# Attention, output product, second norm, gate logits and softmax in one block of a graph network with experts

**Profiler page.** How to read it: one execution, slowest core, us unless ns; L and a number is a source line. 1 busy time by engine, 2 the same in 40 slices (tenths; PEclk the granted TensorE clock), 3 DMA queues, 4 the chain that set the end, 5 groups by cost and what they waited for, 6 DMA issues and landing times. The chain is left out here.

```text
span 1793.5 us, 24649 instructions
## 1 busy us (share of the span) xinstructions
PE 1386.6 (77%) x7824; PEld 1244.1 (69%) x7825; DVE 1140.8 (64%) x1775; ACT 500.1 (28%) x851; POOL 287.3 (16%) x279
## 2 busy tenths in 40 slices
PE   2779975367896956999999992999976156988885
PEld 1337732247685956999999992899974045888784
DVE  7776553359999955898998972333323885445442
ACT  2122322211120122554545433322202101334221
POOL 2000000127261000000000001200000401445453
PEclk9569965579897987999999996899996555999997
DMA  5000003633331369621222206611103312566744
GB/s 146 14 22 30 25 32 96 179 109 101 99 115 46 104 149 203 160 73 55 71 77 65 56 22 185 193 52 52 53 28 112 106 37 85 134 148 146 185 87 91
DMA packets 79566, 167.74 MB, mean 94 GB/s; under 512 B 14660, under 2 KB 42334, under 8 KB 78005
## 3 DMA queue, kind: packets, MB, share of 16 engines
q1 hardware_dynamic: 56391, 116.91, 23.1%
q0 software_dynamic: 7040, 25.17, 7.0%
q10 hardware_dynamic: 16074, 24.86, 5.0%
HBM read 114.56 MB, written 52.35 MB: 93 GB/s over the span
## 5 line engine op out<-in xcount | busy, mean ns | idle before, releaser
L1091 PE MATMUL at_acc<-at_h,at_q 125*125 (+1 forms) x2400 | 397.0, 329 | 37.6 <-DVE at_q L1037 37.6
L1091 PEld LDWEIGHTS at_acc<-at_h,at_q 125*125 125x125 f32 x2400 | 396.2, 189 | 38.4 <-issue 38.4
L803 DVE CUSTOM_DVE_ANT_0 pj_junk<-pj_as_bc,far 125x1250 bf16<-125x1250 f32 x120 | 220.3, 1899 | 20.0 <-DMA pj_as_bc<-as_dram 20.0
L1022 DVE SCALAR_TENSOR_TENSOR at_x<-at_d_bc,src_score 125x1250 f32<-125x1250 f32 x120 | 181.6, 1514 | 43.9 <-DMA at_cntt<-cntt_dram 23.1
L978 ACT ACTIVATE at_x<-at_x,src_score 125x1250 f32<-125x1250 f32 x120 | 158.1, 1338 | 147.0 <-DVE at_x L1022 146.9
L1037 DVE SCALAR_TENSOR_TENSOR at_q<-at_x,at_cntt 125x1250 f32<-125x1250 f32 x120 | 174.3, 1454 | 4.6 <-ACT at_x L978 4.6
L326 PE MATMUL ps_c<-b1h,a1h 125*128 x476 | 114.0, 369 | 25.9 <-issue 18.3
L1143 POOL TENSOR_TENSOR mx_w_lo<-mx_w,mx_w_hi 128x768 fp32r<-128x768 f32 x9 | 18.3, 2038 | 571.4 <-ACT mx_w_hi L1191 571.4
L326 PEld LDWEIGHTS ps_c<-b1h,a1h 125*128 x476 | 47.6, 104 | 88.4 <-issue 54.0
L1260 PE MATMUL mx_acc<-mx_w_hi,mx_emb_hi 128*125 128x384 f32 x360 | 94.9, 345 | 2.5 <-DVE mx_emb_lo L1211 1.4
L476 DVE TENSOR_TENSOR b1h<-cols,col_t 125x1256 f16 x119 | 95.9, 805 | 0.0
(11 more groups left out here) (291 smaller groups left out, 2576.5 us busy)
## 6 DMA issues: line engine op xcount, KB each, us to landing
ex_w<-in_w_dram SPq DMA_DIRECT2D x16, 1152.0 KB, 6.7
at_d_bc<-dd_dram SPq DMA_DIRECT2D x12, 1093.8 KB
h_dram<-pj_ht ACTq DMA_DIRECT2D x30, 337.8 KB
agg_dram<-at_agg SPq DMA_DIRECT2D x12, 840.0 KB
mx_a_in<-agg_dram ACTq DMA_DIRECT2D x30, 336.0 KB
pj_w<-in_W_dram SPq DMA_DIRECT2D x18, 384.0 KB, 4.6
mx_w<-in_W_out_dram SPq DMA_DIRECT2D x18, 384.0 KB, 3.6
at_h<-h_dram SPq DMA_DIRECT2D x2, 3377.5 KB
```

Of the source, the lines that this page charges most:

```text
L803: dve.tensor_tensor_reduce(out=junk[:, j % 2, :], in0=as_bc[:, h % 2, :], in1=far[:, j, :], scale=1.0, scalar=-3e38, op0=ALU.add, op1=ALU.max,
L1022: dve.scalar_tensor_tensor(out=x[:, i % XB, :], in0=d_bc[:, k, 0, :], scalar=src_flat[:, bass.ds(at, 1)], in1=d_bc[:, k, 1, :], op0=ALU.ad ...
L1091: last = pe.matmul(acc[:, b, o * CH:(o + 1) * CH], q[:, i % QB, j * P:(j + 1) * P], hs, start=(i == 0 and o == 0), stop=(i == NT - 1), ski ...
```

**Old kernel.**

| what | value |
|---|---|
| median of three runs | 1791.86 us |
| the profiled execution's own time | 1795.28 us |
| its span | 1793.5 us |
| TensorE (PE) busy | 1386.6 us, 77% |
| VectorE (DVE) busy | 1140.8 us, 64% |
| ScalarE (ACT) busy | 500.1 us, 28% |
| GpSimd (POOL) busy | 287.3 us, 16% |
| granted TensorE clock, mean | 0.852 |

**Computes.**

```python
def gat_conv(x, src, dst, W, a_src, a_dst, b):      # 3 layers, H = 4 heads, C = 192
    ...
    p = jnp.exp(e - m[dst]); s = segment_sum(p, dst)
    alpha = p / (s[dst] + 1e-16)
    out = segment_sum(alpha[:, :, None] * h[src], dst)
    return out.reshape(N, H * C) + b                 # N = 1250 nodes, H * C = 768
...
node_emb = jnp.concatenate([relu(gat_conv(...)) for each layer], axis=1)   # 1250 x 2304
x = x + relu(node_emb @ W_out + b_out)               # W_out 2304 x 768
xf = layernorm(x)
scores = softmax(xf @ gate_weight.T)                 # 8 experts
vals, idx = top_k(scores.T.reshape(-1), 2500)        # the pairs of expert and node taken
...                                                  # h = gelu(xf @ w1 + b1); y = h @ w2 + b2
x = x + sum over experts of gate * y
```

**Patch.**

`attend` and `mix` become one function and one block, `attend_mix`, which also does the second norm, the gate logits and the softmax, tile by tile, and `experts` starts at the search. The buffers `x` and `q` are four each instead of five. The first seven chunks of the output matrix are split during head 10 (ScalarE the high part, VectorE the low part), the others by VectorE alone after attention. The aggregates of the last two heads stay in SBUF. The turning of the next tile is spread over the chunks of a product. The gate logits are a plain float32 product with a turned gate matrix that small strided loads bring. The low half of the split of the output matrix leaves GpSimd.

```diff
-    QB = 5
-    XB = 5
+    QB = 4
+    XB = 4
+    RING = 3
+    EARLY = 7
+    KEPT = 2 * C
+    READ = L * D - KEPT
+    SLOTS = 4
+    TURN_AT = (1, 3, 5, 7, 9)
+    LOGITS_AT = 11
...
@block.sync
+                for c in range(RING):
+                    load_w(c)
+                sp.dma_start(bout[:, :], bout_dram...broadcast_to([P, D])).then_inc(consts_in, 16)
+                sp.dma_start(bias[:, :], b_dram.rearrange("(c p) -> p c", p=128), ...).then_inc(consts_in, 16)
+                for c in range(KD):
+                    sp.dma_start(gw_t[:, c, :], gw_dram[:, c * 128:(c + 1) * 128].rearrange("e p -> p e"), ...
+                                 ).then_inc(consts_in, 16)
                 with sp.Fori(0, LAST) as g:
                     for k in range(2):
                         sp.wait_ge(x_made, g * (2 * NT) + (k * NT + NT))
                         load_d(g + 1, k)
                         store(g, k)
+                for c in range(RING, RING + 2):
+                    load_w(c)
                 for k in range(2):
-                    store(LAST, k)
+                    sp.wait_ge(agg_stored[k], LANDED * (LAST + 1))
+                load_a(0)
+                for c in range(RING + 2, EARLY + RING):
+                    load_w(c)
+                sp.wait_ge(x_made, HEADS * NT)
+                sp.wait_ge(turned, NG5)
+                load_a(1)
+                for t in range(2):
+                    load_x(t)
+                for c in range(EARLY + RING, KM):
+                    load_w(c)
+                for t in range(NT):
+                    if t + 2 < NT:
+                        sp.wait_ge(turned, (t + 2) * NG5)
+                        load_a(t + 2)
+                        if t + 2 >= BANKS:
+                            sp.wait_ge(turned, (2 * (t + 2 - BANKS) + 2) * NG5)
+                        load_x(t + 2)
+                    store_xn(t)
...
@block.scalar
+                head(LAST, 0, True, split_weights)       # w_high(0..6) between the exponentials
+                head(LAST, 1, False, relu_first)         # relu(0, 0..2)
+                for n in range(3, NG5):
+                    relu(0, n)
+                for t in range(NT):
+                    if t + 1 < NT:
+                        relu(t + 1, 0)
+                        relu(t + 1, 1)
+                    if t:
+                        root(t - 1)
+                    if t + 1 < NT:
+                        for n in range(2, NG5):
+                            relu(t + 1, n)
+                    if t:
+                        keep_xt(t - 1)
+                root(NT - 1)
+                keep_xt(NT - 1)
+                act.wait_ge(shifted, 1)
+                act.activation(sc[:, :, :], sc[:, :, :], ACT.Exp).then_inc(sc_exped, 1)
...
@block.vector
+                def w_both(c):
+                    dve.wait_ge(w_loaded[c % RING], 16 * (c // RING + 1))
+                    dve.tensor_copy(w_split[:, c, 0, :], w[:, c % RING, :]).then_inc(w_hi_made, 1)
+                    w_low(c)
...
+                head(LAST, 0, True, split_weights)       # w_low(0..6) after weigh(3..9)
                 head(LAST, 1, False)
+                split(0, 0)
+                w_both(EARLY)
+                split(0, 1)
+                for c in range(EARLY + 1, KM):
+                    w_both(c)
+                for t in range(NT):
+                    if t:
+                        add(t - 1)
+                        normalise(t - 1)
+                    if t + 1 < NT:
+                        for part in range(2):
+                            split(t + 1, part)
+                add(NT - 1)
+                normalise(NT - 1)
+                dve.wait_ge(lg_made, NT)
+                ...                                      # maximum, difference, sum, reciprocal, product
...
@block.tensor
+                def multiply(t):
+                    k = t % 2
+                    for c in range(KM):
+                        if t + 1 < NT and c in TURN_AT:
+                            turn_group(t + 1, TURN_AT.index(c))
+                        if t >= 2 and c == LOGITS_AT:
+                            logits(t - 2)
+                        if c in (0, 12):
+                            pe.wait_ge(emb_made, 2 * t + (c // 12 + 1))
+                        if c == 0 and t:
+                            pe.wait_ge(biased, t)
+                        if t == 0:
+                            pe.wait_ge(w_lo_made, c + 1)
+                        for e_part, w_part in ((emb_hi, 0), (emb_hi, 1), (emb_lo, 0)):
+                            for o in range(2):
+                                last = pe.matmul(mac[:, o, 0:384], e_part[:, k, c, 0:P], ...)
+                    last.then_inc(mixed, 1)
+                    if t:
+                        turn_normed(t - 1)
...
+                two_heads(LAST)                          # with turn_group(0, 0..2) at i = 3, 4, 5 of the last head
+                pe.wait_ge(agg_made, (HEADS + 1) * BANKS)
+                pe.wait_ge(consts_in, 32 + 16 * KD)
+                for n in range(3, NG5):
+                    turn_group(0, n)
+                for t in range(NT):
+                    multiply(t)
+                logits(NT - 2)
+                turn_normed(NT - 1)
+                logits(NT - 1)
```

More of the change, by code:

```diff
@@ L889, in _, with attend_mix @@
                 turn_dd(L - 1)
-def attend(nc, sem, h_dram, cntt_dram, dd_dram, src_score, src_score2, agg_dram):
+EX = 8
+HD = 384
+KH = HD // 128
+TAKEN = 2 * N
+PLACES = 10
+DIGITS = 7
+ROUNDS = PLACES + 1
+TT = 128
+GN = 2 * TT
+LIMITS = N // GN + 1
+FILLED = N - N // TT * TT
+SL = 2 * (TAKEN // GN + EX + 2)
+NOBODY = 4096
+def attend_mix(nc, sem, h_dram, cntt_dram, dd_dram, src_score, src_score2, agg_dram, ident, b_dram, w_dram, bout_dram,
+               x_dram, gw_dram, xn_dram, sc):
     HEADS = L * H
-    QB = 5
-    XB = 5
+    QB = 4
+    XB = 4
@@ L900, in attend @@
     LEAD = 2
     PIECES = ((0, 1), (1, 4), (4, NT))
+    KM = L * D // 128
+    RING = 3
+    EARLY = 7
+    KEPT = 2 * C
+    READ = L * D - KEPT
+    GROUPS = tuple((a, min(4, KM - a)) for a in range(0, KM, 4))
+    NG5 = len(GROUPS)
+    SLOTS = 4
+    TURN_AT = (1, 3, 5, 7, 9)
+    BANKS = NT // 2
+    ROOM = 194304
+    base = nc.sbuf_base + (-nc.sbuf_base) % 32
+    LOGITS_AT = 11
     with ExitStack() as ctx:
+        ctx.enter_context(nc.sbuf_tensor("am_room", [128, ROOM // 4], F32))
+        at = lambda name, shape, dt, offset: nc.alloc_sbuf_tensor_at(name, shape, dt, offset=base + offset)
@@ new lines, in attend_mix @@
+        h_sb = at("at_h", [P, L * NT * H, CH], F32, 30720)
+        cntt = at("at_cntt", [P, NT, N], U16, 123360)
+        x = [at(f"at_x{k}", [P, N], F32, (10016, 148384, 153408, 158432)[k]) for k in range(XB)]
+        q = at("at_q", [P, QB, N], F32, 163456)
+        r = at("mx_r", [128, KM, P], F32, 30720)
+        a_in = at("mx_a_in", [P, READ], F32, 39744)
+        w_split = at("mx_w_split", [128, KM, 2, D], F32R, 47424)
+        emb_hi = at("mx_emb_hi", [128, 2, KM, P + 1], F32R, 158016)
@@ L925, in attend, with slot_of @@
         agg_stored = [sem("at_agg_stored0"), sem("at_agg_stored1")]
+        w_loaded = [sem(f"mx_w_loaded{c}") for c in range(RING)]
+        consts_in = sem("mx_consts_in")
+        w_hi_made = sem("mx_w_hi_made")
+        w_lo_made = sem("mx_w_lo_made")
+        a_loaded = sem("mx_a_loaded")
+        x_loaded = [sem("mx_x_loaded0"), sem("mx_x_loaded1")]
+        turned = sem("mx_turned")
+        r_made = sem("mx_r_made")
+        emb_hi_made = sem("mx_emb_hi_made")
+        emb_made = sem("mx_emb_made")
+        mixed = sem("mx_mixed")
+        biased = sem("mx_biased")
+        x2_made = sem("mx_x2_made")
+        lstep = sem("mx_lstep")
+        var_made = sem("mx_var_made")
+        rooted = sem("mx_rooted")
+        normed = sem("mx_normed")
+        xn_stored = [sem("mx_xn_stored0"), sem("mx_xn_stored1")]
+        ln_turned = sem("mx_ln_turned")
+        xt_made = sem("mx_xt_made")
+        lg_made = sem("mx_lg_made")
+        shifted = sem("mx_shifted")
+        sc_exped = sem("mx_sc_exped")
         LAST = HEADS // 2 - 1
-        BANKS = NT // 2
+        def slot_of(group):
+            k = group % SLOTS
+            return tp_first[:, k, :] if k < 3 else tp_late[:, 0, :]
         with nc.Block() as block:
@@ L994, in _, with head @@
                 act.sem_inc(agg_made, BANKS)
-                def head(g, k, more):
+                def head(g, k, more, between=None):
                     for i in range(2, NT):
                         exps(g, k, i)
+                        if between is not None:
+                            between(i)
                     if more:
@@ L1050, in invert, with w_low, head @@
                         dve.reciprocal(inv[:, k, b, :], total[:, k, b, :]).then_inc(inv_made, 1)
-                def head(g, k, more):
+                def w_low(c):
+                    dve.wait_ge(w_hi_made, c + 1)
```

(88 more changed lines are left out.)

420 lines of the change are left out of this document (137 added, 283 removed).

**Estimate beforehand.** Two seams with no engine busy, around output products with TensorE 95% busy, were taken as the bound. 27 us saved at the first tile, 14 given back, search 43 us earlier, 3 us allowed for stalls: 1752 us, range 1738 to 1768.

**Outcome.** The kernel now needs 1.5% less time.

The changed kernel takes 1765.68 us (median of four, 1764.64 to 1767.24) where the kernel before took 1792.95 us beside it: a ratio of 0.985, 95% interval 0.983 to 0.987, so 27 us faster. The forecast was 1752 us, with 1738 to 1768 as its range. The measured time lies inside the range, near its upper end. The gain is clear of noise, but it is 1.5% where 2.2% was forecast. With a margin of 2% that is "same" and not "faster", and the forecast had given "same" a chance of 0.02: too little, with a forecast so close to the margin.

A forecast was written before the change was run, and what follows sets the result against it.

The forecast's parts named there:

- attention ends some 5 us later: End of attention: 12 transposes at 0.146 us in the last head, plus 3 us for weight splits and slow small loads.
- seven splits nearly fit: Attention heads: VectorE is busy 30.2 of 33.0 us a head, so the seven weight splits almost fit in.
- The third term: Last head of attention: 12 transposes at 0.146 us each, part of attention ending some 5 us later.
- the first tile ends about 32 us after attention: First output product: starts about 3 us after attention, tile ends near 1117 us against 1144, 27 us saved.
- The wait for the second tile's aggregates inside the first tile: First output product: turning tile 1 inside it waits for aggregates fetched only then, 7 us more.
- nine tiles take 1.6 us more each: Output products: each of nine tiles gets 12 small products or transposes, so 14 us of the saving come back.
- the scores of the last tile, the block border and the experts' constant take 28.5 us: Before the search: last tile's tail 15.5 us, block border 1.5, second expert constant landed and split about 11.5 into the block.
- four buffers instead of five might starve TensorE in each head: Attention's twelve heads, strongest way to the other side: 4.5 us a head, 54 us, giving 1803 us; slower had chance 0.04.
- nothing behind the search's start changes: From the threshold search to the kernel's end: times stay as before, so the search's 43 us gain carries through.
- The 3 us allowed for unseen stalls: Whole kernel: an allowance of 3 us for stalls not seen, included in the 1752 us.
- the seams: Around the output products: no engine busy for 42.6 us after attention and 53 us from last statistics to threshold search.

**Why the prediction was right on the direction, and 14 us too low.**

The main cause of the gain is that work which stood alone between the blocks now runs beside TensorE's products. The output matrix is fetched and in part split, and the first tile's aggregates are fetched, while attention still runs; the norm, the turning and the gate logits of nine of the ten tiles run inside the output products. Two seams around the output products shrank: from the last head to the first finished tile 67.6 us became 33.6, from the last finished tile to the search 56.0 became 29.4. That is 60.6 us. Of these 38 us were given back before the search starts: 18.5 us because attention ends later, 19.5 us because nine tiles take longer. The search then starts 22.6 us earlier, and the kernel ends 27 us earlier by its medians. Two runs bear this out. Leaving the norm and the logits to the end turns the gain into a loss (ratio 1.005 to the kernel before, instead of 0.985). Leaving the matrix unsplit until attention is over costs 4 thousandths (ratio 0.989). What the joining of the blocks and the aggregates kept in SBUF give by themselves was not measured.

**That attention ends some 5 us later: this step failed.** It ends 18.5 us later. The prediction named both causes, the seven weight splits on VectorE and the slow loads ahead of a head's rows, and gave them 3 us together. They cost 13.0 us for the loads and 5.1 in head 10 for the splits, of which 4.1 are left when attention ends. The third term, 12 transposes of the first tile in the last head, was put at 1.8 us; with the early splits taken out, 1.3 us are left for it.

- The loads: the SyncE queue reached the score rows of head 2 at 745.5 us instead of 708.3, behind 1.2 MB of the output matrix, two biases and the gate matrix in pieces of 4 bytes. The six loads of that matrix, 24 KB in all, held the queue for 21.4 us. The prediction named only the small loads ahead of the rows, not the 1.2 MB of the matrix that the change puts there as well, and allowed hardly any time for them. VectorE waited 14.3 us for the rows, TensorE 9.1 us for VectorE. TensorE's granted clock in the 8 us behind this wait was 0.67, which by estimate added 2.6 us. Whether five buffers instead of four would have kept TensorE busy for longer was not tried. With all these loads behind the rows of heads 2 and 3, the kernel took 1758.3 us instead of 1770.4 on the same chip, 12.2 us less. With only the small ones moved the wait shrank from 14.3 to 6.8 us, so about half of it is the small loads and the rest the matrix. The time of that kernel shows it less well: 3 us by the ratios, inside the intervals. The Trainium skill says, in "DMA: Bandwidth & Descriptors" under "Rules for kernel authors", that a strided last dimension lowers to one descriptor per element. The traces agree: from 640 to 800 us the changed kernel moved 9114 packets under 512 bytes and the kernel before 530, and the gate matrix and the layer bias, both loaded with such a stride, have 8448 elements together. The 24 KB of the gate matrix held the queue for longer than the 8.2 us of the 1.2 MB ahead of them.
- The splits: the prediction took VectorE's 30.2 busy us of 33.0 and said that seven splits nearly fit. They are 6.7 us of work, so that 3.9 us had no room even on average. TensorE's data were in time. What came late was VectorE's last duty in the head, the inverses of the sums, which stand behind the splits in its order: they began at 1062.8 us, 5.1 us later than the 32.7 us of a head would have it. TensorE waited 3.8 us for banks to be freed. With no split during the head it took 32.7 us instead of 37.8. In this profile head 11 took 32.9 us; in the changed kernel timed again it took 35.4, with a granted clock of 0.68 instead of 1.00 in the 8 us behind the wait.

**That the first tile ends about 32 us after attention: right.** From the end of TensorE's last attention product at 1098.3 to the first addition at 1129.8 it is 31.5 us. The wait for the second tile's aggregates inside the first tile came too, 4.4 us of idle time where 7 were named.

**That nine tiles take 1.6 us more each, for 12 small operations: too small by a quarter.** They take 2.2 us more, 19.5 in all instead of 14. The missing term is a wait, not work: it grew by 5.4 us, and 5.5 are missing. Before, the next tile was turned between two products, and that covered the time in which VectorE empties the accumulators (1.1 us of waiting in ten tiles). The change spreads the turning over the chunks, and 6.5 us of waiting appear. With the norm's work taken out of the loop as well, the wait grew to 11.9 us, and a tile still took 22.2 us instead of 21.3. So of the 2.2 us a tile, 1.2 are the small operations less the wait that they hide, and 1.0 is there without them, with 1.2 us a tile more of this wait than before the change.

**That the scores of the last tile, the block border and the experts' constant take 28.5 us: right in sum, 29.4, by luck.** The last tile's norm, logits and softmax take 12.3 us (15.5 were named), and the block border 0.3 (1.5 were named). The constant was to be landed and split 11.5 us into the block. It landed at 1363.8, 10.6 us into the block, but its split into a high and a low part took 6.2 us more, and the search started 16.9 us into the block. So two terms were 4.4 us too large and one 5.4 too small. The missing piece is a collision. GpSimd began to split a weight 0.14 us ahead of the low part of the constant, which has two inputs in SBUF and took 5.72 us instead of 0.95. With the constant issued first, that instruction took 0.95 us, and the search started 12.9 us earlier. The Trainium skill's "GPSIMD Engine Reference", section "Specifications", names contention between GpSimd and VectorE instructions with two SBUF inputs. The traces agree: the 5.72 us are the rest of GpSimd's instruction of 5.04 us and the 0.95 us of VectorE's own, to within 0.2 us. In the kernel without the early split, where VectorE's instruction began 0.08 us ahead of GpSimd's, it took 0.95 us.

**That four buffers instead of five might starve TensorE in each head: it did not happen.** Heads 3 to 9 take 32.7 us each, in both kernels.

**That nothing behind the search's start changes: not quite.** From there to the lists it is 2.5 us shorter, because one of GpSimd's four splits is now spent ahead of the search: VectorE's instructions in the search that meet the splits are stretched by 11.2 us in all instead of 13.7. The experts' part was 5.8 us shorter in this one pair of profiles, and why stays open; in the six other profiles of changed kernels it is only 1.0 to 3.4 us shorter than before the change.

**That the total is off by only 14 us is partly luck.** The search started 20.6 us later than forecast. The 3 us allowed for unseen stalls, the 2.5 us in the search and the 5.8 us of the experts' part took more than half of that back, and the last two were not forecast. Two sums and a reading of the prediction are off as well: its own terms put the last product at 1323.5 us and not 1321, and 54 us on top of 1752 are 1806 and not 1803. And the seams were not without busy engines: before the change TensorE was busy for 29.4 of the 52.9 us of the second, with the turning and the logits of ten tiles.

**What to carry to other kernels.**

When work is moved into an earlier stage, its loads move too: look up what that stage's own queue must deliver next and put the new loads behind it, above all small strided ones. Compare what is added with what is free before saying that it fits (here 6.7 us with 2.8), and look for what stands last in the engine's turn: here the inverses that free the banks, late by 5.1 of the 6.7 us. Count a new wait of TensorE for more than its length where the trace shows a lower granted clock behind it. And a wait that was covered by some other work comes back when that work is spread elsewhere, so ask of each piece moved what it was hiding.

**What the runs showed of the hardware.**

- Six strided loads of 4 KB each, in pieces of 4 bytes, hold the SyncE queue for 9.0 us when little else moves, for 10.9 us right behind 1.2 MB, and for 21.4 us behind the same 1.2 MB and 7.7 MB issued ahead of that. One of the six issues takes most of it (5.8, 7.5 and 18.3 us), the others 0.6 us each.
- A VectorE subtraction of 8x768 elements takes 0.95 us alone and 5.72 us when it begins 0.14 us behind a GpSimd instruction of two inputs that takes 5.04 us. A bitwise OR of 125x7 elements takes 0.17 us alone and 4.98 beside such an instruction.
- TensorE waited 3.8 us behind a stretch that it had filled. In the 8 us behind the wait the granted clock was 1.00 in one profile, with 49 products, and 0.66 to 0.79 in five others, with 33 to 39. Behind a wait of 9.1 us it was 0.67, with 33.
- Six float32 products of 128x125 by 128x8 stand in the trace as 12 records.
